# Decoder layer on one core: router product before the value products, two layer norms on ScalarE, the end of routing one iteration later

## The chip, the core and the metric

One core of a Trainium2 chip runs the whole program. Its engines work side by side, each through its own list of instructions, and wait for each other through semaphores: TensorE (PE in the rows; its weight loads are PEld), VectorE (DVE), ScalarE (ACT), GpSimd (POOL) and SyncE (SP), whose queue issues most of the DMAs. The metric is the device time of one launch in microseconds (us); lower is better.

## What is computed

A decoder layer on x of 8 x 512 tokens by 256 features, in fp32: self attention with 16 heads, cross attention with an additive score term, and a mixture of 8 experts of which each token takes two. Every part is followed by a layer norm.

```python
# self attention: 16 heads of 16, softmax, output projection, residual, layer norm with gamma and beta
x = _layernorm(x + _L0_attn_ref(x, wq, bq, wk, bk, wv, bv, wo, bo, gamma, beta))
# cross attention: one head of 256, scores + (b_risk + b_prio - b_impl) * fside, values of ctx
x = _layernorm(x + _L0_xattn_ref(x, ctx, ctx, fside, fside, fside, Wq, bq, Wk, bk, Wv, bv, ...))
# experts
router_logits = einsum('bth,eh->bte', x, router_w)
topk_values, topk_indices = top_k(router_logits, 2)
topk_weights = softmax(topk_values)
h1 = gelu(einsum('bth,efh->btef', x, w1) + b1)
expert_outputs = einsum('btef,ehf->bteh', h1, w2) + b2
x = _layernorm(x + sum(chosen expert_outputs * topk_weights))
```

## The kernel before

The 4096 tokens are 32 units of 128. A software pipeline goes over iterations n = -3 to 34, and in each iteration every engine works on several units at once: `front` (unit n+3: projections), `peak` (n+2: maxima of the scores), `row` (n+1), `soft` (n: exponentials and value products), `attn` (n-1: the end of self attention and its two norms), `cross` (n-2: cross attention) and `route` (n-3: last norm, router, choice of experts, scatter to DRAM). All seven are present in iterations 3 to 28. Iterations 29 to 34 drain the pipeline: no peaks after 29, no exponentials after 31.

An iteration has 16 slots, k = 0 to 15, written out by hand in the same order on every engine. At each even slot TensorE runs `scores`: four matmuls into `pm` (for the maxima, L763) and four into `pe_` (for the exponentials, L768). VectorE then takes the maxima of `pm` (L1133), and ScalarE the exponentials of `pe_` (L926). The next `scores` waits for both (`s_red`, `s_exp`). What an engine has to do besides stands in its `side` function (on VectorE `prompt`, ahead of the slot's maximum, and `side`, behind it). So the maximum of a slot can start only when all work that is written ahead of it on VectorE is done.

The lines that matter here:

- TensorE slot 0: L786 (last value products of self attention), L639 (Q and K projection, into bank `pz[:, 0]`). Slot 2: L645 (transposes of `x1`, wait for `s_x1`), L650 (V projection into `pz[:, 1]`). Slot 3: L659 (transposes of `ot` into `pv[:, 1]`), L665 (transposes of `pl` into `pz[:, 1]`; they wait until VectorE's L1034 has read the V projection there). Slot 8: L786 twice over (16 instructions of value products), then the router product L712 into `pv[:, 1]`, which waits until ScalarE's L858 has read the rows of maxima there. Slot 10: L717, L723; slot 11: L727 and L728, the counts of chosen experts, which need VectorE's `chosen`. Slot 14: L740.
- VectorE slot 0: L1006, then `x1`, the norm of self attention (L1011), then the maximum. Slot 1: L1019, the biases of Q and K. Slot 2: `pl`, the norm of cross attention (L1029), then the maximum. Slot 3: L1034, bias of V. Slot 8, behind the maximum: nine instructions from L1074 to L1088 that choose the experts. Slot 12, behind the maximum: twelve instructions from L1098 to L1112, the end of routing (gate weights, slot of each token in its expert's region). Slot 13: L1117 and statistics. Slot 15: L1054 (`y2`) and its statistics.
- ScalarE slot 1: L845 (`ot`), L901 (scaled side input). Slot 2: L863 (`x1t`), L868. Slot 3: L873 (`x2t`), L876 (second copy of `pl`). Slot 7: L858.
- GpSimd: `rstd` (L548) raises a variance to the power -1/2, once for each norm. L584 scatters the two copies of `pl` at slot 13. L561 and L563 split the maxima.
- SyncE: L422 stores `pl` into `sums` when `s_x2` rises.

After the pipeline comes the expert phase (71 tiles of 128 rows), and then the last layer norm.

## Time and profile before

| | before |
|---|---|
| median of 3 runs | 1461.67 us (1460.97 to 1463.3) |
| the profiled execution | 1459.03 us, of which the span of the trace is 1457.2 us |
| TensorE busy | 1292.8 us (89%) |
| VectorE busy | 853.1 us (59%) |
| ScalarE busy | 642.3 us (44%) |
| GpSimd busy | 398.1 us (27%) |

The busy shares are means over phases with different limits. The pipeline over units runs to about 890 us. From 901 us to 1411 us the expert phase keeps TensorE busy without a gap. The last layer norm takes the rest. A row of a timeline gives the start, the duration, the engine and line, the operation, the tiles that it writes and reads, and in brackets how long the engine sat idle before it and for whom.

### The profile page before, as it was taken

The page shows a single profiled execution, that of the slowest core. Times are in us where ns is not written, and L with a number is a line of the kernel's source. Part 1 is how long each engine was busy: PE and PEld are TensorE (multiplying, and loading weights), DVE is VectorE, ACT ScalarE, POOL GpSimd, SP SyncE. Part 2 cuts the span into 40 slices and gives each one's busy share as a digit, 9 for nine tenths or more (in the row PEclk, how much of TensorE's full clock was granted, in tenths as well). Part 3 has the DMA queues.
Part 4 walks back from the last instruction along what each step waited for, and adds up shares of the span by engine and source line. Part 5 has one row for each costly group of instructions (what it writes and reads, how often), then busy time and mean ns, then how long its engine had stood idle before and what let it go on. Part 6 is the DMA issues. An engine that isn't in the chain of part 4 may idle for free.

```text
span 1457.2 us, 29023 instructions
## 1 busy us (share of the span) xinstructions
PE 1292.8 (89%) x8862; PEld 899.0 (62%) x8863; DVE 853.1 (59%) x2341; ACT 642.3 (44%) x1387; POOL 398.1 (27%) x431
## 2 busy tenths in 40 slices
PE   3689999999989999999998974999999999999990
PEld 1335454454545454454544444999999999999980
DVE  2577887878787887878787644333333333333325
ACT  0056555565656555565656641333333333333322
POOL 3012232323223231323222323322222222222222
PEclk8699999999999999999999986999999999999995
DMA  4243323222222323222221562222222222222216
GB/s 141 81 144 107 94 75 99 76 88 87 83 94 79 97 75 104 71 91 85 82 86 61 201 240 87 45 36 37 35 37 37 39 34 38 37 36 36 36 19 234
DMA packets 93309, 119.04 MB, mean 82 GB/s; under 512 B 29760, under 2 KB 68928, under 8 KB 91040
## 3 DMA queue, kind: packets, MB, share of 16 engines
q1 hardware_dynamic: 79440, 98.79, 21.0%
q0 software_dynamic: 13776, 19.09, 7.5%
q8 instruction: 49, 0.80, 0.2%
q14 instruction: 44, 0.36, 0.1%
HBM read 59.62 MB, written 31.93 MB: 63 GB/s over the span
## 4 chain that ended last, share of the span: by engine, by line
PE 77%; DVE 13%; issue 5%; ACT 1%; POOL 1%; DMA 1%; SPq 0%; DVEq 0%; POOLq 0%; ACTq 0%
PE p_pv L827 17%; PE p_pm L763 9%; PE p_pm L814 9%; PE p_pe L814 9%; PE p_pv L786 8%; DVE b_nmx L1133 6%; PE p_pz L639 5%; PE p_pz L740 4%; PE p_pz L693 4%; PE p_pz L732 2%; PE p_pz L671 2%; PE p_pz L679 2%; PE p_pz L686 1%; PE p_pv L712 1%; DVE b_arena L1019 1%
## 5 line engine op out<-in xcount | busy, mean ns | idle before, releaser
L926 ACT ACTIVATE b_arena<-p_pe 128x1024 f32<-128x1024 f32 x256 | 262.0, 1023 | 271.0 <-PE p_pe L768 263.7
L1133 DVE TENSOR_REDUCE b_nmx<-p_pm 128x2 f32<-128x1024 f32 x256 | 311.8, 1218 | 70.8 <-PE p_pm L763 70.6
L827 PE MATMUL p_pv<-b_arena,b_kx 128*128 x1136 | 256.8, 379 | 0.0
L763 PE MATMUL p_pm<-b_halves 32*128 32x512 f32 x1024 | 192.3, 451 | 71.2 <-DVE b_nmx L1133 37.6
L610 POOL DMA_INDIRECT sums<-b_vx,b_kept x71 | 143.3, 2018 | 357.7 <-DVE b_vx L1205 318.3
L827 PEld LDWEIGHTS p_pv<-b_arena,b_kx 128*128 128x128 f32 x1136 | 210.6, 190 | 25.6
L1205 DVE SCALAR_TENSOR_TENSOR b_vx<-p_pv,b_kept,b_bw 128x256 f32<-128x256 f32 x71 | 34.4, 484 | 307.7 <-PE p_pv L827 229.7
L768 PE MATMUL p_pe<-b_halves 32*128 32x512 f32 x1024 | 188.5, 444 | 1.4 <-ACT b_arena L926 1.2
L763 PEld LDWEIGHTS p_pm<-b_halves 32*128 32x128 f32 x1024 | 79.3, 187 | 149.6 <-DVE b_nmx L1133 78.7
L548 POOL TENSOR_TENSOR b_rs<-b_ve,b_half 128x1 f32<-128x1 f32 x96 | 61.2, 637 | 369.2 <-DVE b_ve L978 368.2
L944 ACT ACTIVATE b_kx<-p_pm,b_b 128x128 f32<-128x128 f32 x288 | 82.1, 368 | 173.6 <-PE p_pm L814 173.6
L944 ACT ACTIVATE b_kx<-p_pe,b_b 128x128 f32<-128x128 f32 x280 | 79.8, 368 | 170.4 <-PE p_pe L814 170.4
L814 PE MATMUL p_pm<-b_x1t,b_arenaf 128*128 128x128 f32 x1152 | 136.8, 278 | 0.0
L814 PEld LDWEIGHTS p_pm<-b_x1t,b_arenaf 128*128 128x128 f32 x1152 | 133.9, 195 | 0.1
L814 PE MATMUL p_pe<-b_x2t,b_arenaf 128*128 128x128 f32 x1120 | 130.8, 275 | 0.0
L786 PE MATMUL p_pv<-b_arena 128*17 128x512 f32 x1024 | 129.0, 599 | 0.0
L814 PEld LDWEIGHTS p_pe<-b_x2t,b_arenaf 128*128 128x128 f32 x1120 | 127.8, 192 | 0.0
L1187 DVE COPY b_arenaf<-b_arena 128x2048 f32 x71 | 87.1, 1227 | 40.1 <-issue 34.8
L584 POOL DMA_INDIRECT sorted_x<-b_pl,b_slot x64 | 65.2, 1019 | 100.4 <-DVE b_pl L1111 90.7
L768 PEld LDWEIGHTS p_pe<-b_halves 32*128 32x128 f32 x1024 | 76.8, 183 | 7.6 <-ACT b_arena L926 5.9
L639 PE MATMUL p_pz<-b_arena 128*128 128x512 f32 x128 | 71.1, 683 | 10.8 <-POOL b_before L541 10.8
L567 POOL TENSOR_TENSOR b_arena<-b_arena 128x512 fp32r<-128x512 f32 x32 | 41.5, 1298 | 139.5 <-ACT b_arena L868 139.5
(154 smaller groups left out, 1682.1 us busy)
## 6 DMA issues: line engine op xcount, KB each, us to landing
b_halves<-b_arena SPq DMA_DIRECT2D x128, 128.0 KB
b_arena<-in_w SPq DMA_DIRECT2D x16, 1024.0 KB, 6.2
b_xg<-sorted_x SPq DMA_DIRECT2D x71, 129.0 KB, 2.0
b_halves<-b_arena SPq DMA_DIRECT2D x32, 256.0 KB
b_phi<-in_phi SPq DMA_DIRECT2D x32, 256.0 KB, 2.9
values<-b_arena SPq DMA_DIRECT2D x32, 136.0 KB, 1.7
b_arena<-values SPq DMA_DIRECT2D x128, 34.0 KB, 1.9
b_arena<-in_xt SPq DMA_DIRECT2D x32, 128.0 KB, 2.4
```

The costliest lines, as they stand in the source:

```text
L584: pool.indirect_dma_start(sorted_x, bass.IndirectOffsetOnAxis(ap=slot[:, g, c:c + 1], axis=0), pl[:, g, c, :], None, bounds_check=NE * REG ...
L610: pool.indirect_dma_start(sums, bass.IndirectOffsetOnAxis(ap=kept[:, t.r, 1:2].bitcast(U32), axis=0), yo[:, t.r % 2, :], None, bounds_chec ...
L639: last = nc.tensor.matmul(pz[:, 0, :], xt[:, front.r, e, :], wqkv[:, e, 0:2 * E], start=e == 0, stop=e == ET - 1)
L763: done = nc.tensor.matmul(pm[:, i, :], q[peak.r][r, j * P:j * P + P], k[peak.r][r, :], start=first, stop=last)
L768: done = nc.tensor.matmul(pe_[:, i, :], k[soft.r][r, j * P:j * P + P], q[soft.r][r, :], start=first, stop=last)
L786: nc.tensor.matmul(osum[OW * h:OW * h + VW, :], vs[:, u.r, h, jj * VW:jj * VW + VW], prob[:, (jj * HEADS + h) * S:(jj * HEADS + h + 1) * S ...
L814: last = nc.tensor.matmul(hbank[:, c // 4, (c % 4) * P:(c % 4) * P + P], w1f[:, t.r % 2, e * FF + c * P:e * FF + c * P + P], xT[:, e, :], ...
L827: last = nc.tensor.matmul(pv[:, o.r % 2, 0:E], hidden[o.r % 2][:, c * P:c * P + P], arena2[:, bass.ds(expert * (FC * E) + c * E, E)], star ...
L926: act.activation(prob[:, c0:c0 + 2 * S], pe_[:, :, :].rearrange("p a s -> p (a s)"), ACT.Exp, scale=0.25).then_inc(s_exp, 1)
L944: last = act.activation(hidden[t.r % 2][:, c * P:c * P + P], (pm, pe_)[t.r % 2][:, c // 4, (c % 4) * P:(c % 4) * P + P], ACT.Gelu, bias=b1 ...
L1133: dve.tensor_reduce(nmx[:, peak.r % 2, c0:c0 + NJ + 1:NJ], pm[:, :, :], AX.X, ALU.max, negate=True).then_inc(s_red, 1)
L1187: dve.tensor_copy(w1f[:, n.r % 2, :], w1[:, bass.ds(expert * (ET * FF), ET * FF)]).then_inc(s_fw, 1)
```

## The change

The norms `x1` and `pl` are computed by ScalarE instead of VectorE, as scale times input plus offset. GpSimd makes the offset: it negates the mean (L568 of the new file), takes the power as before and multiplies the two (`ofs`). `x1` stands at ScalarE's slot 0 ahead of L845, and both copies of `pl` at slot 1 behind L845 and ahead of L901; the copy at slot 3 (L876) goes away. On TensorE the router product moves from behind slot 8's value products to ahead of them, and the V projection of slot 2 ahead of the transposes of `x1`. Of the end of routing only the two instructions that read the counts in `pv[:, 1]` stay at slot 12; the other ten run at slot 1 of the next iteration, and the scatter on GpSimd at slot 5 of the next iteration (in the last unit at slot 13, as before). The transposes of `ot` at slot 3 now wait for the first two steps of the end of routing only.

```diff
+        def placed(k, early, route):
+
+            old = route.plus(-1)
+            if k == early and old.real() and old.off < UNITS - 1:
+                return old
+            if k == 13 and route.off == UNITS - 1:
+                return route
+            return None
...
+            def rstd_and_offset(which, ready, count, negated, rooted, done, n):
+                pool.wait_ge(ready, at(count - 1))
+                pool.tensor_tensor(nmean[:, which:which + 1], mv[:, which, 0:1], minus[:], ALU.mult).then_inc(negated, 1)
+                rstd(which, ready, count, rooted)
+                pool.wait_ge(negated, at(n))
+                pool.wait_ge(rooted, at(n))
+                pool.tensor_tensor(ofs[:, which:which + 1], nmean[:, which:which + 1], rs[:, which:which + 1], ALU.mult).then_inc(done, 1)
...
                 if route.real():
-                    rstd(2, s_l5, 5 * route.n + 5, s_rs5)
+                    rstd_and_offset(2, s_l5, 5 * route.n + 5, s_nm5, s_rs5, s_of5, route.n + 1)
...
                     if k == 14 and attn.real():
-                        rstd(1, s_l2, 5 * attn.n + 5, s_rs2)
+                        rstd_and_offset(1, s_l2, 5 * attn.n + 5, s_nm1, s_rs2, s_of1, attn.n + 1)
...
-                    if k == 13 and route.real():
-                        pool.wait_ge(s_rd, at(7 * route.n + 7))
-                        pool.wait_ge(s_pl2, at(route.n + 1))
-                        g = route.r % 2
+                    late = placed(k, 5, route)
+                    if late:
+                        pool.wait_ge(s_rd, at(7 * late.n + 7))
+                        pool.wait_ge(s_pl2, at(late.n + 1))
+                        g = late.r % 2
                         pool.nop(nofuse=True)
                         for c in range(2):
                             pool.indirect_dma_start(sorted_x, bass.IndirectOffsetOnAxis(ap=slot[:, g, c:c + 1], axis=0),
...
+                if k == 2 and front.real():
+                    bank(1, s_q32, 2 * front.n + 2)
+                    for e in range(ET):
+                        last = nc.tensor.matmul(pz[:, 1, 0:E], xt[:, front.r, e, :], wqkv[:, e, 2 * E:3 * E], start=e == 0, stop=e == ET - 1)
+                    last.then_inc(s_pvv, 1)
                 if k == 2 and cross.real():
                     pe.wait_ge(s_x1, at(cross.n + 1))
                     bank(0, s_x1te, cross.n + 1)
                     for e in range(ET):
                         last = nc.tensor.transpose(pz[:, 0, e * P:e * P + P], x1[:, cross.r % 2, e * P:e * P + P], identf[:])
                     last.then_inc(s_x1t, 1)
-                if k == 2 and front.real():
-                    bank(1, s_q32, 2 * front.n + 2)
-                    for e in range(ET):
-                        last = nc.tensor.matmul(pz[:, 1, 0:E], xt[:, front.r, e, :], wqkv[:, e, 2 * E:3 * E], start=e == 0, stop=e == ET - 1)
-                    last.then_inc(s_pvv, 1)
                 if k == 3 and attn.real():
                     pe.wait_ge(s_ot, at(attn.n + 1))
                     if row.real():
                         pe.wait_ge(s_mrow, at(row.n))
                     if route.real() and not route.first():
-                        pe.wait_ge(s_rd, at(7 * route.n))
+                        pe.wait_ge(s_rd, at(7 * route.n - 5))
                     for c in range(NJ):
...
+            def router(route, row, attn):
+
+                if route.real():
+                    pe.wait_ge(s_x2te, at(route.n + 1))
+                    if row.real():
+                        pe.wait_ge(s_mrow, at(row.n + 1))
+                    elif attn.real():
+                        pe.wait_ge(s_c, at(attn.n + 1))
+                    else:
+                        pe.wait_ge(s_rd, at(7 * route.n - 5))
+                    for e in range(ET):
+                        last = nc.tensor.matmul(scores8, x2t[:, e, :], rw[:, e, :], start=e == 0, stop=e == ET - 1)
+                    last.then_inc(s_rt, 1)
...
+                    if k == 8:
+                        router(st_["route"], st_["row"], st_["attn"])
...
+                if k == 0 and cross.real():
+                    act.wait_ge(s_of1, at(cross.n + 1))
+                    if not cross.among_first(2):
+                        act.wait_ge(s_x1t, at(cross.n - 1))
+                        act.wait_ge(s_l5, at(5 * cross.n - 8))
+                    act.activation(x1[:, cross.r % 2, :], z1[:], ACT.Identity, bias=ofs[:, 1:2], scale=rs[:, 1:2]).then_inc(s_x1, 1)
+                if k == 1 and route.real():
+                    g = route.r % 2
+                    act.wait_ge(s_of5, at(route.n + 1))
+                    if not (route.among_first(2)):
+                        old = route.plus(-2)
+                        uses = 2 * old.b + old.r // 2
+                        act.wait_ge(s_x2d[g], at(16 * uses + 16))
+                        act.wait_ge(s_sc[g], at(32 * uses + 32))
+                    for c, done in ((0, s_x2), (1, s_pl2)):
+                        act.activation(pl[:, g, c, 0:E], y2[:], ACT.Identity, bias=ofs[:, 2:3], scale=rs[:, 2:3]).then_inc(done, 1)
...
-                if k == 3 and route.real():
-                    act.wait_ge(s_x2, at(route.n + 1))
-                    act.activation(pl[:, route.r % 2, 1, 0:E], pl[:, route.r % 2, 0, 0:E], ACT.Copy).then_inc(s_pl2, 1)
...
-                if k == 0 and cross.real():
-                    dve.wait_ge(s_rs2, at(cross.n + 1))
-                    if not cross.among_first(2):
-                        dve.wait_ge(s_x1t, at(cross.n - 1))
-                    dve.tensor_scalar(x1[:, cross.r % 2, :], z1[:], mv[:, 1, 0:1], rs[:, 1:2], ALU.subtract, ALU.mult).then_inc(s_x1, 1)
...
-                if k == 2 and route.real():
-                    g = route.r % 2
-                    dve.wait_ge(s_rs5, at(route.n + 1))
-                    if not (route.among_first(2)):
-                        old = route.plus(-2)
-                        uses = 2 * old.b + old.r // 2
-                        dve.wait_ge(s_x2d[g], at(16 * uses + 16))
-                        dve.wait_ge(s_sc[g], at(32 * uses + 32))
-                    dve.tensor_scalar(pl[:, g, 0, 0:E], y2[:], mv[:, 2, 0:1], rs[:, 2:3], ALU.subtract, ALU.mult).then_inc(s_x2, 1)
...
+                    if not cross.first():
+                        dve.wait_ge(s_pl2, at(cross.n))
...
+                    if not attn.first():
+                        dve.wait_ge(s_x1, at(attn.n))
...
                 if k == 12 and route.real():
-                    g = route.r % 2
-                    c0 = 7 * route.n
-                    dve.wait_ge(s_e2, at(route.n + 1))
-                    dve.tensor_scalar(gate[:, 2:3], gate[:, 1:2], 1.0, None, ALU.add).then_inc(s_rd, 1)
                     dve.wait_ge(s_pf, at(route.n + 1))
                     dve.tensor_tensor(base[:], prefix, cnt[:], ALU.add).then_inc(s_rd, 1)
-                    dve.wait_ge(s_rd, at(c0 + 2))
+                    dve.tensor_tensor(cnt[:], cnt[:], totals, ALU.add).then_inc(s_rd, 1)
+                late = placed(k, 1, route)
+                if late:
+                    g = late.r % 2
+                    c0 = 7 * late.n
+                    dve.wait_ge(s_e2, at(late.n + 1))
+                    dve.tensor_scalar(gate[:, 2:3], gate[:, 1:2], 1.0, None, ALU.add).then_inc(s_rd, 1)
+                    dve.wait_ge(s_rd, at(c0 + 3))
                     dve.reciprocal(pl[:, g, 0, E:E + 1], gate[:, 2:3]).then_inc(s_rd, 1)
                     for c in range(2):
                         last = dve.tensor_tensor_reduce(out=ohb[:, c, :], in0=oh[:, c, :], in1=base[:], scale=1.0, scalar=0.0,
                                                         op0=ALU.mult, op1=ALU.add, accum_out=slotf[:, c:c + 1])
                     last.then_inc(s_rd, 1)
-                    dve.tensor_tensor(cnt[:], cnt[:], totals, ALU.add).then_inc(s_rd, 1)
                     dve.wait_ge(s_rd, at(c0 + 5))
                     dve.tensor_copy(slot[:, g, :], slotf[:])
                     dve.tensor_tensor(pl[:, g, 1, E:E + 1], gate[:, 1:2], pl[:, g, 0, E:E + 1], ALU.mult).then_inc(s_rd, 1)
...
```

TensorE, slot 8 of an iteration. `b_rw` and `b_x2t` are the router's operands, `p_pv<-b_arena` the value products. Before:

```order
L768 MATMUL p_pe<-b_halves 128x512
L786 MATMUL p_pv<-b_arena 17x512 x8
L712 MATMUL p_pv<-b_rw,b_x2t 128x8 x2
L763 MATMUL p_pm<-b_halves 128x512
L768 MATMUL p_pe<-b_halves 128x512
```

Now:

```order
L795 MATMUL p_pe<-b_halves 128x512
L767 MATMUL p_pv<-b_rw,b_x2t 128x8 x2
L816 MATMUL p_pv<-b_arena 17x512 x8
L790 MATMUL p_pm<-b_halves 128x512
L795 MATMUL p_pe<-b_halves 128x512
```

The router product has changed places with the value products.

VectorE, from slot 0 to slot 3. `TENSOR_REDUCE` is the maximum of a slot. Before:

```order
L1006 TENSOR_TENSOR b_vx<-p_pz,b_bvx 128x256
L1011 TENSOR_SCALAR b_x<-b_z,b_mv,b_rs 128x256
L1133 TENSOR_REDUCE b_nmx<-p_pm 128x2
L1019 TENSOR_TENSOR b_arena<-p_pz,b_arena 128x4x4x16 x2
L1029 TENSOR_SCALAR b_pl<-b_y,b_mv,b_rs 128x256
L1133 TENSOR_REDUCE b_nmx<-p_pm 128x2
L1034 TENSOR_TENSOR b_arena<-p_pz,b_arena 128x16x16
```

Now:

```order
L1056 TENSOR_TENSOR b_arena<-p_pz,b_arena 128x4x4x16 x2
L1135 TENSOR_SCALAR b_gate<-b_gate 128x1
L1137 RECIPROCAL b_pl<-b_gate 128x1
L1139 ISA b_ohb,b_slotf<-b_oh,b_base 128x8
L1139 ISA b_slotf 128x1
L1139 ISA b_ohb,b_slotf<-b_oh,b_base 128x8
L1139 ISA b_slotf 128x1
L1143 CAST b_slot<-b_slotf 128x2
L1144 TENSOR_TENSOR b_pl<-b_gate,b_pl 128x1
L1145 CAST b_pl<-b_ids 128x2
L1146 TENSOR_SCALAR b_ids<-b_ids 128x2
L1167 TENSOR_REDUCE b_nmx<-p_pm 128x2
```

Both norms have left, and the end of routing stands between L1019 (now L1056) and the maximum of slot 2.

TensorE, slots 2 and 3. Before:

```order
L768 MATMUL p_pe<-b_halves 128x512
L645 MATMUL p_pz<-b_identf,b_x 128x128 x2
L650 MATMUL p_pz<-b_arena 128x256 x2
L659 MATMUL p_pv<-b_identf,b_ot 128x128 x4
L665 MATMUL p_pz<-b_identf,b_pl 128x128 x2
L763 MATMUL p_pm<-b_halves 128x512
```

Now:

```order
L795 MATMUL p_pe<-b_halves 128x512
L668 MATMUL p_pz<-b_arena 128x256 x2
L674 MATMUL p_pz<-b_identf,b_x 128x128 x2
L683 MATMUL p_pv<-b_identf,b_ot 128x128 x4
L689 MATMUL p_pz<-b_identf,b_pl 128x128 x2
L790 MATMUL p_pm<-b_halves 128x512
```

The V projection has gone ahead of the transposes of `x1`; the transposes of `pl` are still last.

## Rows read from the trace of the kernel before

**Rows 1.** Busy times by stretch, one middle iteration: window, its length, then busy us (instructions).

```profile
490.52:515.74 25.22, 23.18 (x170) 12.54 (x170) 20.26 (x56) 14.63 (x25) 6.97 (x10) 1.00 0.28 87
```

**Rows 2.** The same view for four slot pairs of one iteration.

```profile
483.37:486.85 3.48, 2.66 (x17) 1.77 (x18) 3.20 (x19) 1.02 (x1) 1.44 (x2) 1.00 0.04 17
...
490.41:493.64 3.23, 2.79 (x21) 1.86 (x20) 2.63 (x5) 1.86 (x3) 0.43 (x1) 1.00 0.12 41
...
499.81:502.86 3.05, 3.05 (x30) 1.19 (x30) 2.39 (x5) 2.31 (x4) 0.00 (x0) 1.00 0.34 83
502.86:505.80 2.94, 2.27 (x20) 1.64 (x20) 2.53 (x11) 1.71 (x3) 0.00 (x0) 1.00 0.68 213
```

**Rows 3.** Timeline, TensorE, same iteration: start us, us, instruction, idle before it.

```profile
493.31 0.41 PE L665 MATMUL p_pz<-b_identf,b_pl 128*128 128x128 f32 x2 [0.17 <-DVE b_arena L1034]
...
502.31 0.61 PE L712 MATMUL p_pv<-b_rw,b_x2t 128*128 128x8 f32 x4
...
505.80 0.50 PE L763 MATMUL p_pm<-b_halves 32*128 32x512 f32 x1 [0.68 <-DVE b_nmx L1133]
```

**Rows 4.** Timeline, VectorE, same stretch.

```profile
483.23 0.14 DVE L1098 TENSOR_SCALAR b_gate<-b_gate 128x1 f32<-128x1 f32 x1
...
484.20 0.48 DVE L1117 SCALAR_TENSOR_TENSOR b_z<-b_z,b_rs,b_xb 128x256 f32<-128x256 f32 x1
...
485.53 1.22 DVE L1133 TENSOR_REDUCE b_nmx<-p_pm 128x2 f32<-128x1024 f32 x1
...
486.85 0.48 DVE L1054 SCALAR_TENSOR_TENSOR b_y<-p_pz,b_sum,b_x 128x256 f32<-128x256 f32 x1
...
488.51 0.41 DVE L1011 TENSOR_SCALAR b_x<-b_z,b_mv,b_rs 128x256 f32<-128x256 f32 x1
...
490.52 0.76 DVE L1019 TENSOR_TENSOR b_arena<-p_pz,b_arena 128x256 f32<-128x256 f32 x2 [0.47 <-PE p_pz L639]
...
491.51 1.22 DVE L1133 TENSOR_REDUCE b_nmx<-p_pm 128x2 f32<-128x1024 f32 x1
492.74 0.42 DVE L1034 TENSOR_TENSOR b_arena<-p_pz,b_arena 128x256 f32<-128x256 f32 x1
494.48 1.23 DVE L1133 TENSOR_REDUCE b_nmx<-p_pm 128x2 f32<-128x1024 f32 x1 [1.32 <-PE p_pm L763]
...
502.96 0.17 DVE L1074 COPY b_lg<-p_pv 128x8 f32<-128x8 f32 x1 [0.73 <-PE p_pv L712]
...
504.52 1.22 DVE L1133 TENSOR_REDUCE b_nmx<-p_pm 128x2 f32<-128x1024 f32 x1
...
507.32 1.22 DVE L1133 TENSOR_REDUCE b_nmx<-p_pm 128x2 f32<-128x1024 f32 x1
```

**Rows 5.** Timeline, ScalarE, same stretch.

```profile
488.71 0.60 ACT L845 ACTIVATE b_ot<-p_pv 128x512 f32<-128x512 f32 x1
...
491.28 1.02 ACT L926 ACTIVATE b_arena<-p_pe 128x1024 f32<-128x1024 f32 x1 [1.36 <-PE p_pe L768]
...
499.91 0.59 ACT L858 ACTIVATE b_mrow<-p_pv 8x512 f32<-8x512 f32 x1 [1.08 <-PE p_pv L701]
```

**Rows 6.** Groups by line, ScalarE: copy in the iterations, scaled form at the end.

```profile
L876 ACT ACTIVATE b_pl<-b_pl 128x256 f32<-128x256 f32 x23 | 9.4, 410 | 0.0
...
L955 ACT ACTIVATE b_arena<-b_arena,b_fnb,b_frs 128x256 f32<-128x256 f32 x16 | 8.7, 593 | 33.3 <-DVE b_fnb L1233 33.3
```

**Rows 7.** Groups by line and form, GpSimd: instruction, count, busy us, mean ns.

```profile
L548 POOL TENSOR_TENSOR b_rs<-b_ve,b_half 128x1 f32<-128x1 f32 x71 | 45.4, 639 | 265.4 <-DVE b_ve L978 264.8
...
L563 POOL TENSOR_TENSOR b_mx<-b_nmx,b_mx 128x16 fp32r<-128x16 f32 x24 | 5.6, 233 | 1.9
```

**Rows 8.** Timelines of the drain: ScalarE after the last peaks, VectorE at the last unit.

```profile
814.83 0.71 ACT L901 ACTIVATE b_arenaf<-b_phi,b_coef 128x512 f32<-128x512 f32 x1
...
866.50 0.41 DVE L1011 TENSOR_SCALAR b_x<-b_z,b_mv,b_rs 128x256 f32<-128x256 f32 x1 [0.76 <-POOL b_rs L548]
```

**Rows 9.** Timeline, TensorE, early iterations.

```profile
39.89 1.22 PE L763 MATMUL p_pm<-b_halves 32*128 32x512 f32 x4 [1.35 <-DVE b_nmx L1133]
```

More of the change, by code:

```diff
@@ L183, in build_decoder @@
         rs = sb("rs", [P, 3], F32)
+        nmean = sb("nmean", [P, 3], F32)
+        ofs = sb("ofs", [P, 3], F32)
+        minus = sb("minus", [P, 1], F32)
         x1 = sb("x1", [P, 2, E], F32)
@@ L524, in _ @@
         def _(pool):
-            for t, v in ((identf, 0.0), (identb, 0.0), (before, 1.0), (onesb, 1.0), (half, -0.5)):
+            for t, v in ((identf, 0.0), (identb, 0.0), (before, 1.0), (onesb, 1.0), (half, -0.5), (minus, -1.0)):
                 pool.memset(t[:], v).then_inc(s_k, 1)
@@ L702, in side @@
                     last.then_inc(s_mt, 1)
-                if k == 8 and route.real():
-                    pe.wait_ge(s_x2te, at(route.n + 1))
-                    if row.real():
-                        pe.wait_ge(s_mrow, at(row.n + 1))
-                    elif attn.real():
-                        pe.wait_ge(s_c, at(attn.n + 1))
-                    else:
-                        pe.wait_ge(s_rd, at(7 * route.n))
-                    for e in range(ET):
-                        last = nc.tensor.matmul(scores8, x2t[:, e, :], rw[:, e, :], start=e == 0, stop=e == ET - 1)
-                    last.then_inc(s_rt, 1)
                 if k == 10 and attn.real():
```

6 lines of the change are left out of this document (5 added, 1 removed).

## The prediction

> **What bounds the kernel now.** I read the busy times by stretch first. A full iteration takes 25.22 us and TensorE is busy for 23.18 of them, at a granted clock of 1.00 [rows 1]. So in the pipeline TensorE's own work is the floor and 2.04 us of each iteration are waits. The same view by pairs of slots says where they are [rows 2]: 0.82 in slots 14 and 15 (3.48 less 2.66), 0.67 in slots 10 and 11 (2.94 less 2.27), 0.44 in slots 2 and 3 (3.23 less 2.79). The timeline of TensorE names who ends them. The `scores` of slot 12 waits 0.68 for VectorE's maximum, the transposes of `pl` 0.17 for VectorE's L1034 [rows 3]. The timeline of VectorE shows why [rows 4]: the maximum of slot 10 starts at 504.52, since the choice of experts stands ahead of it and itself waits 0.73 for the router product, and from there to slot 0's maximum VectorE works without a gap. The expert phase has no part in this.
>
> **Router product first.** In slot 8 `scores` starts at 499.81 [rows 2] and takes 0.66 us. ScalarE's copy of the rows of maxima ends at 499.91 + 0.59 = 500.50 [rows 5], which hid behind the value products and now does not: the product starts at about 500.60, so 0.13 is added, and slots 8 and 9 take 3.18 instead of 3.05. The product takes 0.61 [rows 3], and the choice may begin at 501.25. It must follow the maximum of slot 8, which ends near 502.2, so the choice ends 1.56 later (504.52 less 502.96 [rows 4]), at 503.75. The maximum of slot 10 then waits for its own matmuls. Without work ahead, a maximum starts 0.84 behind its `scores` (494.48 against 493.64 [rows 2, 4]), here 502.99 + 0.84 = 503.83. It ends at 505.05. TensorE needs 2.27 for slots 10 and 11 [rows 2], until 505.25. The wait goes, and 0.68 is saved.
>
> **Slot 12.** From the maximum of slot 10 to that of slot 12 VectorE needs 2.80 (504.52 to 507.32 [rows 4]). Now it runs from 503.83 to 506.63 and ends at 507.85. TensorE, from 505.25, gets to `scores` of slot 14 at 507.90, which is 2.65 instead of 2.79.
>
> **End of routing out of slot 12.** In VectorE's timeline it takes 0.97 (483.23 to 484.20 [rows 4]). Two instructions stay, about 0.20. Slot 14's maximum comes at 507.76 + 0.20 + 1.33 (484.20 to 485.53 [rows 4]) = 509.29 and ends at 510.51. TensorE's own 2.66 [rows 2] ends at 510.56, so the next `scores` starts at about 510.60: 2.70 instead of 3.48. Slots 8 to 15 take 3.18 + 2.26 + 2.65 + 2.70 = 10.79 instead of 12.26, so 1.47 is saved.
>
> **Slots 0 and 1.** TensorE is bound by its own work there, for 3.56 (486.85 to 490.41 [rows 2]). `x1` leaves VectorE (0.41 [rows 4]), but slot 0's maximum was in time already: worth nothing here.
>
> **Slots 2 and 3 pay some back.** The end of routing now stands between L1019 and the maximum of slot 2. I reckon its ten instructions at 0.91: the 0.97 less 0.06 for the one that no longer separates them. Before, L1019 to that maximum took 0.99, of which 0.32 was `pl` [rows 4]. Now it takes 0.67 + 0.91 = 1.58. L1034 waited for the V projection behind the maximum (1.23 from its start to L1034's); with the projection first that is 1.13. So L1034 comes 0.59 - 0.10 = 0.49 later, and I take 0.47. The transposes of `pl` wait for it before and after. The V projection's new place therefore doesn't help TensorE: it is ready early and then idles about 1.05 us for L1034 instead of 0.17. Slots 2 and 3 take 3.70 instead of 3.23.
>
> **What must stay hidden.** ScalarE: a copy of this size takes 0.41, the form with scale and bias from SBUF 0.59 [rows 6], about 0.50 in a row. Three are added between slot 0's exponential and slot 2's, which starts after an idle 1.36 [rows 5], and the copy at slot 3 goes. The chain is `x1`, L845, two `pl`, L901: L845 started 1.86 behind slot 0's `scores` (488.71), so ScalarE is free at 1.86 + 0.50 + 0.50 + 1.00 + 0.61 = 4.47, against a start of the exponential at 4.43 (491.28). It just fits. If it does not, there is room behind it: the exponential lasts 1.02 [rows 5] and must end before `scores` of slot 4, at 3.56 + 3.70 = 7.26, which leaves 1.8, or some 1.5 with the copies that follow it. GpSimd: the power takes 0.64, a small multiply 0.23 [rows 7]. For `pl` the power starts 1.50 behind L1054 and the offset is there at 1.50 + 0.64 + 0.10 + 0.23 = 2.47; ScalarE asks for it at 2.86. The negated mean comes before that. The scatter at slot 5 has nothing behind it on GpSimd until slot 11, and its source buffer is written again only two iterations after `pl`; SyncE's store of `pl` comes sooner than before, ahead of its wait for L1034's `s_q32`. All this costs nothing, and if the cover were gone, each 0.1 us an iteration would be 2.6 us.
>
> Here a rule speaks against the change. The trace says that the norm is dearer on ScalarE, 0.59 against 0.41 [rows 4, 6]. The Trainium skill, "ScalarE: Activation LUTs", Rules for kernel authors, says to do adds and multiplies on VectorE. The trace agrees for one instruction; by that rule `pl` stays ahead of slot 2's maximum and the gain would be 0.32 x 25 = 8 us less.
>
> **Drain.** In iterations 30 to 32 no maxima are left and ScalarE sets the pace: L901 follows its predecessor without idle time [rows 8], and the exponential follows L901. Three norms of 0.50 enter this chain, partly against time won by the earlier statistics: I take 1.45 for each of three, 4.4. In iteration 33, `x1` waited 0.76 for GpSimd, which was busy with the scatter [rows 8]. That wait goes, but L863 now queues behind `pl` and L901: nothing. At the last unit the extra multiply and the slower first copy are bare: 0.4. Sum 4.8 us.
>
> **The sum.** Slots 8 to 15 gain in iterations 3 to 28: 26 x 1.47 = 38.2. Iteration 29 has no projection and gives about 0.65 + 0.33 = 1.0. Slots 2 and 3 lose in iterations 4 to 28: 25 x 0.47 = 11.8. The drain loses 4.8. Net gain 38.2 + 1.0 - 11.8 - 4.8 = 22.6 us. The profiled execution took 1459.03 us (span 1457.2), 2.6 below the median of the runs, 1461.67; on the execution the sum gives 1436.4, on the median 1439.1. I predict **1439**.
>
> **Rivals.**
> - *Less is paid back* (chance 0.15). The other placements cost less than reckoned: the moved end of routing is shorter on the path, or the drain hides the norms. For it speaks that TensorE's wait at L665 was only 0.17; against it, that VectorE's chain is counted from its own rows. With neither cost the time is 1461.7 - 38.2 - 1.0 = 1422.5; with half of them 1431, which is still the forecast's case. I take 1425 for this one.
> - *ScalarE becomes the bound at the turn of the iteration* (0.15). It has to take five instructions in order, and two of them wait for GpSimd. If offset or norms come 2 us late, 0.5 is bare in each iteration: 13 us, 1452. For it speaks the exact fit above; against it the 1.5 us behind it.
> - *The router's move does not do what it says* (0.05). If slot 10's maximum still starts late, because the copy of the maxima holds the product back, the 0.68 stays and the 0.13 is paid: 26 x 0.68 = 17.7 less, 1457.
> - *TensorE's clock falls in the new gap* (0.05, slower). The place is slots 2 and 3, idle for 1.05 in one piece. Early in the kernel, after an idle 1.35, four matmuls of `scores` take 1.22 [rows 9], against 0.66 later: the lower of the two levels, 1.2 GHz. If the slots 4 to 9 behind the gap ran so, some 5.8 us of matmuls would take twice as long: 26 x (5.8 - 1.0) = 125 more, 1586. It decides from 1 us of matmuls an iteration at half clock, which eats the gain. Against it: gaps of 0.82 and 0.68 in the same iteration left the clock at 1.00, and the share of idle time falls from 8% to some 5%.
>
> **Range and chances.** The forecast, about 1431 to 1448, has 0.60. The range reaches to the first two rivals, 1425 to 1452. It leaves out the clock, most of the router's case, and the tails. A measurement of this kernel can tell 0.2% (2.9 us). Faster by more than that: 0.92, with the forecast, the first two rivals and half of the third; within it 0.03; slower 0.05.
>
> **What would show it.** Right: an iteration of 24.2 us; no wait of `scores` at slot 12, slot 14's pair near 2.7; a wait near 1 us of the transposes of `pl` for the bias of V, the largest left; ScalarE's exponential of slot 2 within 0.1 us behind its matmuls; the drain some 5 us longer. Wrong: that exponential late and `scores` of slot 4 waiting for ScalarE; VectorE's chain in slot 1 longer than 0.91; a granted clock under 1.00 between 160 and 780 us.

## The result and the profile after

The changed kernel takes 1444.07 us (median of 4 runs, 1442.09 to 1446.84), the kernel before 1461.32 in the same comparison. The ratio is 0.9881, with a 95% interval of 0.9861 to 0.9901: a gain of 17.3 us where 22.6 was forecast, inside the range of 1425 to 1452. From the page of the changed kernel, its span, the busy times and the shares of the chain of work that ended last:

```profile
span 1445.0 us, 29247 instructions
...
PE 1304.2 (90%) x8862; PEld 907.2 (63%) x8863; DVE 829.4 (57%) x2277; ACT 680.2 (47%) x1451; POOL 420.7 (29%) x560
...
PE 82%; DVE 10%; issue 3%; DMA 2%; ACT 1%; SPq 1%; POOL 0%; POOLq 0%; ACTq 0%; DVEq 0%
```

The profiled execution took 1446.84, its span is 12.2 us shorter than that of before (1457.2). To see where the time went I cut each trace at three points: the first bias of Q and K (L1019, now L1056) in iteration 3, the same in iteration 28, and the first matmul of the experts. All later runs are in the table too. The kernel before ran again beside each set of later runs, with medians of 1459.3 (first four experiments), 1460.6 (next four) and 1458.7 us (last four), so medians from different sets can differ by 2 to 3 us without a cause in the kernels.

| kernel | median, us | to iteration 3 | one iteration | iterations 3 to 28 | drain | rest |
|---|---|---|---|---|---|---|
| before | 1461.3 | 137.2 | 25.23 | 630.8 | 133.1 | 556.1 |
| changed | 1444.1 | 141.1 | 24.13 | 603.5 | 145.1 | 555.3 |
| changed, second set of runs | 1442.2 | 138.0 | 24.14 | 603.5 | 145.0 | 555.1 |
| norms on VectorE in the drain | 1438.2 | 137.1 | 24.14 | 603.6 | 135.1 | 554.7 |
| end of routing at slot 3 | 1420.6 | 138.7 | 23.38 | 585.4 | 138.0 | 555.8 |
| both of these | 1411.0 | 138.7 | 23.38 | 585.4 | 127.7 | 555.5 |
| drain filled with matmuls | 1437.8 | 136.3 | 24.14 | 603.6 | 140.7 | 555.3 |
| before, router first only | 1443.7 | 136.9 | 24.54 | 614.0 | 132.7 | 555.8 |
| router late | 1459.0 | 136.2 | 24.82 | 620.8 | 144.0 | 555.4 |
| norms on VectorE | 1444.4 | 141.1 | 24.46 | 611.3 | 137.4 | 555.1 |
| end of routing at slot 12 | 1448.6 | 136.0 | 24.20 | 605.8 | 148.7 | 555.6 |
| V projection back | 1446.2 | 141.4 | 24.13 | 603.9 | 144.1 | 555.3 |
| start filled with matmuls | 1436.5 | 129.2 | 24.14 | 603.5 | 144.2 | 555.3 |
| both, and start filled | 1403.2 | 129.6 | 23.38 | 585.3 | 126.0 | 554.6 |

The medians are of 4 runs (10 for the late router), the stretches of the one traced execution of each. "One iteration" is the median length of the 25 between the first two cuts. A few of them are up to 0.4 longer and the first is often shorter, so 25 times this number is not quite the stretch beside it. The column "to iteration 3" differs by up to 5 us between kernels whose work up to there is nearly the same (even between the two traces of the changed kernel by 3.1), so I judge an edit by the stretch that it touches and read the medians beside it.

So the full iterations gave 27.4 us, the drain took back 12.0 of them, and 3.9 went to the start in this trace. The pairs of slots of one iteration, busy us of each engine (those of slots 4 and 6, 2.65 and 3.51 long, left out), in answer to [rows 1, 2]:

```profile
478.82:482.45 3.63, 2.79 (x22) 1.90 (x22) 2.97 (x14) 2.83 (x5) 0.56 (x1) 1.00 0.10 36
...
488.61:491.81 3.20, 3.10 (x31) 1.20 (x30) 2.94 (x10) 2.31 (x4) 0.00 (x0) 1.00 0.40 92
491.81:494.00 2.19, 2.19 (x22) 1.64 (x18) 2.06 (x6) 1.11 (x2) 0.00 (x0) 1.00 0.65 216
494.00:496.73 2.73, 2.73 (x23) 1.11 (x21) 2.56 (x8) 1.62 (x2) 0.75 (x1) 1.00 0.50 159
496.73:499.38 2.65, 2.65 (x17) 1.77 (x17) 2.45 (x8) 1.02 (x1) 0.93 (x3) 1.00 0.00 0
499.38:502.95 3.57, 3.57 (x22) 1.12 (x22) 2.71 (x6) 2.67 (x5) 1.31 (x5) 1.00 0.02 5
sum 24.13, PE 23.11 PEld 12.58 DVE 19.53 ACT 15.79 POOL 7.72; mean PE 2.89 PEld 1.57 DVE 2.44 ACT 1.97 POOL 0.96
```

The lengths in order of slots 2, 8, 10, 12, 14 and 0 are 3.63, 3.20, 2.19, 2.73, 2.65 and 3.57; the prediction had 3.70, 3.18, 2.26, 2.65, 2.70 and 3.56. TensorE's timeline has lost the wait of [rows 3] at slot 12 (494.00) and the 0.82 of [rows 2] behind slot 14 (499.38), and has one large wait left, for the bias of V:

```profile
482.11 0.41 PE L689 MATMUL p_pz<-b_identf,b_pl 128*128 128x128 f32 x2 [0.84 <-DVE b_arena L1062]
...
494.00 0.49 PE L790 MATMUL p_pm<-b_halves 32*128 32x512 f32 x1
...
499.38 0.46 PE L790 MATMUL p_pm<-b_halves 32*128 32x512 f32 x1
```

VectorE's timeline, in answer to [rows 4]. The end of routing takes 479.60 to 480.42, 0.82, between L1056 and the maximum of slot 2; the choice of experts (490.96) now follows slot 8's maximum directly, 2.35 behind its `scores`:

```profile
478.93 0.75 DVE L1056 TENSOR_TENSOR b_arena<-p_pz,b_arena 128x256 f32<-128x256 f32 x2 [0.79 <-PE p_pz L663]
479.60 0.14 DVE L1135 TENSOR_SCALAR b_gate<-b_gate 128x1 f32<-128x1 f32 x1
...
480.42 1.22 DVE L1167 TENSOR_REDUCE b_nmx<-p_pm 128x2 f32<-128x1024 f32 x1
481.55 0.41 DVE L1062 TENSOR_TENSOR b_arena<-p_pz,b_arena 128x256 f32<-128x256 f32 x1
...
490.96 0.15 DVE L1104 COPY b_lg<-p_pv 128x8 f32<-128x8 f32 x1
...
492.64 1.23 DVE L1167 TENSOR_REDUCE b_nmx<-p_pm 128x2 f32<-128x1024 f32 x1
```

ScalarE's at the turn of the iteration, in answer to [rows 5]:

```profile
501.20 0.59 ACT L893 ACTIVATE b_x<-b_z,b_ofs,b_rs 128x256 f32<-128x256 f32 x1
501.69 0.59 ACT L874 ACTIVATE b_ot<-p_pv 128x512 f32<-128x512 f32 x1
502.17 1.08 ACT L903 ACTIVATE b_pl<-b_y,b_ofs,b_rs 128x256 f32<-128x256 f32 x2
503.15 0.71 ACT L943 ACTIVATE b_arenaf<-b_phi,b_coef 128x512 f32<-128x512 f32 x1
503.81 1.02 ACT L968 ACTIVATE b_arena<-p_pe 128x1024 f32<-128x1024 f32 x1
```

The chain `x1`, `ot`, two `pl`, side input has no gap, and the exponential of slot 2 starts at 503.81, 0.86 behind its `scores`, where it had been 0.87. It fits to within 0.1, as reckoned.

### The profile page after: what moved, and what is told of

Same layout as the page of the kernel before. It is cut to its first block, busy times and chain, and to the rows that moved or that the text cites. A ratio compares the mean times of both kernels' runs of the same rounds, so it can differ in the third digit from the quotient of the medians.

```text
span 1445.0 us, 29247 instructions
## 1 busy us (share of the span) xinstructions
PE 1304.2 (90%) x8862; PEld 907.2 (63%) x8863; DVE 829.4 (57%) x2277; ACT 680.2 (47%) x1451; POOL 420.7 (29%) x560
## 4 chain that ended last, share of the span: by engine, by line
PE 82%; DVE 10%; issue 3%; DMA 2%; ACT 1%; SPq 1%; POOL 0%; POOLq 0%; ACTq 0%; DVEq 0%
PE p_pv L856 17%; PE p_pm L790 11%; PE p_pm L843 9%; PE p_pe L843 9%; PE p_pv L815 8%; PE p_pz L663 5%; PE p_pz L717 4%; PE p_pz L753 4%; DVE b_nmx L1167 4%; PE p_pz L695 3%; PE p_pz L745 2%; PE p_pz L730 2%; PE p_pz L703 2%; DVE b_arena L1056 1%; PE p_pz L710 1%
## 5 line engine op out<-in xcount | busy, mean ns | idle before, releaser
L843 PE MATMUL p_pm<-b_x1t,b_arenaf 128*128 128x128 f32 x1152 | 136.2, 277 | 0.0
L663 PE MATMUL p_pz<-b_arena 128*128 128x512 f32 x128 | 71.8, 689 | 10.9 <-POOL b_before L557 10.9
## 6 DMA issues: line engine op xcount, KB each, us to landing
b_halves<-b_arena SPq DMA_DIRECT2D x128, 128.0 KB
values<-b_arena SPq DMA_DIRECT2D x32, 136.0 KB, 1.7
b_arena<-in_xt SPq DMA_DIRECT2D x32, 128.0 KB, 2.3
```

The source lines that it names most:

```text
L663: last = nc.tensor.matmul(pz[:, 0, :], xt[:, front.r, e, :], wqkv[:, e, 0:2 * E], start=e == 0, stop=e == ET - 1)
L843: last = nc.tensor.matmul(hbank[:, c // 4, (c % 4) * P:(c % 4) * P + P], w1f[:, t.r % 2, e * FF + c * P:e * FF + c * P + P], xT[:, e, :], ...
```

## The experiments

Theory 1, the one that I held before the experiments, is: the router's move is what gains in slots 8 to 15; VectorE's ten instructions in slot 1 are what makes TensorE wait in slot 2; and in the drain the norms lengthen ScalarE's chain, and the longer waits bring TensorE's clock down.

**Norms on VectorE in the drain.** `[...] and not peak.real()` stands for iterations 30 and later.

```diff
+                if k == 0 and cross.real() and not peak.real():
+                    dve.wait_ge(s_rs2, at(cross.n + 1))
...
+                    dve.tensor_scalar(x1[:, cross.r % 2, :], z1[:], mv[:, 1, 0:1], rs[:, 1:2], ALU.subtract, ALU.mult).then_inc(s_x1, 1)
...
-                if k == 0 and cross.real():
+                if k == 0 and cross.real() and peak.real():
                     act.wait_ge(s_of1, at(cross.n + 1))
...
```

> The changed kernel, but from iteration 30 on (no maxima left) VectorE computes both norms and ScalarE the second copy of pl, as before the change; GpSimd makes no offsets there. In the changed kernel the stretch from the last L1056 to the first expert matmul took 145.3 us against 133.3 before. Theory 1 (the norms on ScalarE's chain lengthen the drain and the longer waits bring TensorE's clock down): the stretch comes back to 131 to 134 us, and the time to about 1432. Rival (the drain was longer for another reason, such as the weight loads of the expert phase or the moved scatter): the stretch stays above 141, the time at 1440 or more. The iterations before stay at 24.13.

The drain fell from 145.1 to 135.1, the median from 1444.1 to 1438.2; the iterations before stayed. The stretch is a little above the 131 to 134 expected, the median 6 above the 1432. First the drain of the changed kernel, ScalarE in iteration 30 and what TensorE waits for there:

```profile
790.61 1.09 ACT L903 ACTIVATE b_pl<-b_y,b_ofs,b_rs 128x256 f32<-128x256 f32 x2
791.60 0.71 ACT L943 ACTIVATE b_arenaf<-b_phi,b_coef 128x512 f32<-128x512 f32 x1
792.21 1.01 ACT L968 ACTIVATE b_arena<-p_pe 128x1024 f32<-128x1024 f32 x1
...
793.27 0.73 PE L795 MATMUL p_pe<-b_halves 32*128 32x512 f32 x4 [1.57 <-ACT b_arena L968]
```

Before, in iteration 30:

```profile
814.34 0.60 ACT L845 ACTIVATE b_ot<-p_pv 128x512 f32<-128x512 f32 x1
814.83 0.71 ACT L901 ACTIVATE b_arenaf<-b_phi,b_coef 128x512 f32<-128x512 f32 x1
815.44 1.01 ACT L926 ACTIVATE b_arena<-p_pe 128x1024 f32<-128x1024 f32 x1
```

Without idle time, `x1`, `ot`, two `pl` and the side input now stand ahead of the exponential, where it had been `ot` and the side input. From the exponential of slot 0 to that of slot 2 it is 3.49 instead of 2.10, in iteration 30 and in iteration 31. Then the granted clock (third number from the end) in windows of 10 us. Before:

```profile
820.00:830.00 10.00, 9.79 (x64) 4.61 (x63) 5.21 (x31) 6.17 (x12) 0.73 (x1) 1.00 0.81 302
```

Changed:

```profile
790.00:800.00 10.00, 8.43 (x42) 4.97 (x40) 1.55 (x12) 7.08 (x14) 4.07 (x8) 0.83 0.96 369
800.00:810.00 10.00, 9.67 (x64) 5.07 (x66) 4.97 (x25) 6.07 (x9) 1.68 (x4) 1.00 0.41 146
810.00:820.00 10.00, 8.21 (x43) 4.54 (x44) 2.69 (x16) 7.02 (x13) 4.36 (x7) 0.73 0.45 144
820.00:830.00 10.00, 10.00 (x49) 4.69 (x47) 2.89 (x14) 4.53 (x9) 0.00 (x0) 0.75 0.22 71
```

With the norms on VectorE there:

```profile
790.00:800.00 10.00, 9.78 (x65) 5.34 (x63) 2.91 (x14) 6.80 (x13) 1.03 (x2) 1.00 0.91 308
...
810.00:820.00 10.00, 9.88 (x67) 4.89 (x65) 3.59 (x17) 6.62 (x13) 1.11 (x2) 1.00 0.66 231
```

Before, the clock was 1.00 up to 860 us, the end of iteration 31 and some us more (behind that it falls in every kernel, 0.75 and less here). In the changed kernel it fell in iterations 30 and 31, to 0.83, 0.73 and 0.75 in three of these windows, and with this edit it is 1.00 again up to the end of iteration 31. What that does to a matmul is in TensorE's timelines. The query projection and the cross scores, before (iteration 31):

```profile
836.26 1.16 PE L671 MATMUL p_pz<-b_x1t,b_arenaf 128*128 128x128 f32 x8
...
838.66 1.88 PE L693 MATMUL p_pz<-b_kx,b_qxt 128*128 128x512 f32 x4
```

and changed (iteration 31, the same lines under their new numbers):

```profile
816.38 2.08 PE L695 MATMUL p_pz<-b_x1t,b_arenaf 128*128 128x128 f32 x8
...
820.39 3.62 PE L717 MATMUL p_pz<-b_kx,b_qxt 128*128 128x512 f32 x4
```

1.16 has become 2.08, and 1.88 has become 3.62: the lower level, 1.2 instead of 2.4 GHz. Theory 1 holds as far as the norms go: without them the drain is short and the clock stays up. The rival needed a drain above 141. That the norms alone bring the clock down does not follow from this run; the next ones bear on it.

**The drain filled.** Extra matmuls in iterations 30 and 31, on the changed kernel:

```diff
+                    if k in (1, 3) and soft.real() and not peak.real():
+                        pe.wait_ge(s_red, 8 * UNITS)
+                        for i in range((k + 1) // 2):
+                            nc.tensor.matmul(pm[:, i, :], identf[:], kx[:, 0:S], start=True, stop=True)
```

> The changed kernel with extra matmuls of 128x512 on TensorE in iterations 30 and 31, one behind slot 1 and two behind slot 3, into the bank of the maxima, which nobody reads any more; their results are not used. They fill TensorE's wait for ScalarE. Theory 1 (the clock is part of the loss: 0.73 and 0.75 granted between 810 and 830 us): the clock stays at 1.00 up to iteration 31, the matmuls of the drain take half as long, and 4 to 6 us come back, 1439; the ScalarE chain itself stays. Rival (the clock follows something else than TensorE's gaps, or costs nothing): 1444 or, with the added work bare, 1447.

```profile
810.00:820.00 10.00, 9.89 (x58) 4.86 (x57) 2.19 (x12) 6.09 (x12) 0.93 (x1) 1.00 0.44 148
```

The clock is 1.00 in both iterations (1.00 in all windows from 780 to 830 us), and with more work the drain is shorter, 140.7 instead of 145.1. The norms stayed where they were, so these 4.4 us are the clock's. They are a lower bound, since the added matmuls are bare: the step from the exponential of slot 2 to that of slot 4 is 2.61 with them and 1.92 in the changed kernel's iteration 30, which makes 1.4 us in two iterations.

**End of routing at slot 3.**

```diff
-                late = placed(k, 1, route)
+                late = placed(k, 3, route)
```

> The changed kernel with the end of routing at slot 3 of the next iteration, behind the bias of V (L1062 there), instead of slot 1. Theory 1 (VectorE's ten instructions in slot 1 are what holds the transposes of pl back): L1062 comes 0.76 earlier, TensorE's wait there falls from 1.0 to about 0.25, an iteration from 24.13 to about 23.37, and the time by 25 x 0.76 = 19 to about 1425. VectorE was idle for 1.32 ahead of slot 4's maximum, so the 0.9 fit there. Rival (the transposes of pl wait for ScalarE's norms): 24.13 and 1444.

An iteration takes 23.38, as expected, and the median is 1420.6, below the 1425 expected. The transposes of `pl` follow their predecessors without a wait, and in 514 us of full iterations TensorE is now busy for 507.3:

```profile
469.19 0.41 PE L689 MATMUL p_pz<-b_identf,b_pl 128*128 128x128 f32 x2
...
186.00:700.00 514.00, 507.29 (x3651) 276.55 (x3644) 431.06 (x1188) 346.27 (x593) 169.55 (x308) 1.00 0.31 93
```

The drain is shorter too, by 7.1, which I had not expected. Most of that is the clock. It does not fall in iterations 30 and 31, though the norms are still on ScalarE and TensorE waits 1.57 for the exponential there as in the changed kernel:

```profile
784.00:794.00 10.00, 7.98 (x52) 4.55 (x48) 4.01 (x21) 7.16 (x12) 5.42 (x11) 1.00 0.27 80
```

The lengths from slot 0's exponential of iteration 30 to the last exponential put the parts in order. They are 35.11 us before and 43.65 in the changed kernel. With the end of routing at slot 3 they are 38.01, with the norms on VectorE as well 35.27, both with the clock at 1.00. So in these two iterations the norms on ScalarE cost 2.7 by themselves, and the lower clock 5.6.

**Both.** The two edits together.

> Both edits of the two runs before it together: norms on VectorE from iteration 30 on, end of routing at slot 3. Theory 1: the two gains add up, 12 + 19, to about 1413. If they have a cause in common (both through the clock, say), less than 20 together, 1425.

1411.0, ratio to before 0.9663 (0.9621 to 0.9706). The gains add up in the stretches: 23.38 an iteration and a drain of 127.7, where 145.1 less 10.0 less 7.1 makes 128.0.

**Router first only.** The kernel before with `router` called ahead of the value products of slot 8.

```diff
...
                     if k % 2 == 0:
                         scores(k // 2, peak, soft)
+                    if k == 8:
+                        router(st_["route"], st_["row"], st_["attn"])
                     u = soft if k else st_["attn"]
```

> The kernel before with one part of the change: the router product ahead of slot 8's value products. Norms, V projection and end of routing as before. Theory 1 (counted with the step lengths that the changed kernel showed): slots 8 and 10 take 3.20 and 2.19, slot 12 2.73, slot 14 3.42, the rest as before, so an iteration takes 24.50 instead of 25.23, and the drain has no loss: 26 x 0.73 = 19 us, about 1441 where the kernel before takes 1460. The router's move alone would be worth as much as the whole change. Rival (the moves help only together, since VectorE stays full from slot 10 to slot 0 and passes the wait on to slot 14): 25.0 or more, 1454.

```profile
501.54 0.46 PE L766 MATMUL p_pm<-b_halves 32*128 32x512 f32 x1 [0.82 <-issue]
```

24.54 an iteration, no loss in the drain (132.7), 1443.7, ratio 0.9897 (0.9874 to 0.9919): this part alone is worth what the whole change is worth. The wait of 0.82 at slot 14's end is untouched, as in [rows 2], and the rival (the wait is only passed on) falls.

**Router late.** The changed kernel with the router product behind the value products of slot 8 again.

```diff
                 for k in range(16):
                     if k % 2 == 0:
                         scores(k // 2, peak, soft)
-                    if k == 8:
-                        router(st_["route"], st_["row"], st_["attn"])
...
+                    if k == 8:
+                        router(st_["route"], st_["row"], st_["attn"])
                     side(k, st_)
```

> The changed kernel without the router's move: product behind slot 8's value products as before. Theory 1: slots 8 to 15 take 3.05 + 2.94 + 2.79 + 2.66 = 11.44 instead of 10.77, an iteration 24.80 instead of 24.13, and the time goes up by 26 x 0.67 = 17, to about 1461: no gain over the kernel before. Rival (with the end of routing out of slot 12 VectorE has room and the late router costs little): 24.2 to 24.4, 1446 to 1450.

```profile
499.29 0.49 PE L790 MATMUL p_pm<-b_halves 32*128 32x512 f32 x1 [0.67 <-DVE b_nmx L1167]
```

The 0.67 at slot 12 is back, an iteration takes 24.82, and the time is 1459.0, ratio 0.9995 (0.9985 to 1.0005): without the router's move nothing that can be measured is left of the gain. The other parts still shorten the full iterations by 10.0 us (620.8 against 630.8), and the drain takes 10.9 back.

**Norms on VectorE everywhere.** As in the first experiment, without the condition on the iteration.

> The changed kernel with both norms back on VectorE in all iterations (and the second copy of pl on ScalarE), router first and end of routing at slot 1. Theory 1: the norm of pl stands ahead of slot 2's maximum again, L1062 comes 0.32 later, an iteration takes 24.45 (25 x 0.32 = 8 us more), while the drain gets back its 10 to 12 us: 1440 to 1442, so moving the norms was worth nothing or less. Rival (ScalarE's norms save more than 0.32 an iteration, through slot 0): 24.8 or more, 1450.

```profile
486.55 0.41 PE L695 MATMUL p_pz<-b_identf,b_pl 128*128 128x128 f32 x2 [1.17 <-DVE b_arena L1085]
```

24.46 an iteration: TensorE waits 1.17 in slot 2 instead of 0.84. The drain is 137.4, and in iteration 30 the clock falls once, though no norm is on ScalarE:

```profile
800.00:810.00 10.00, 9.21 (x34) 5.24 (x34) 2.10 (x8) 5.08 (x11) 2.35 (x3) 0.66 0.79 298
```

So the norms are not the only thing that decides about the clock: it stayed up with them on ScalarE (end of routing at slot 3) and fell with them on VectorE (end of routing at slot 1). Which of the waits ahead of iteration 30 tips it, no run shows. ScalarE's norms gain 611.3 - 603.5 = 7.8 in the full iterations and cost 145.1 - 137.4 = 7.7 in the drain, so they are worth nothing as they stand. The median, 1444.4, is that of the changed kernel, 2 to 4 above the 1440 to 1442 expected.

**End of routing at slot 12.**

```diff
-                late = placed(k, 1, route)
+                late = route if k == 12 and route.real() else None
...
-                    late = placed(k, 5, route)
+                    late = route if k == 13 and route.real() else None
```

> The changed kernel with the end of routing back in slot 12 of the same iteration (counts first), scatter at slot 13. Theory 1: slots 14 and 15 take 3.42 instead of 2.65, slots 2 and 3 2.87 instead of 3.63: an iteration stays at 24.1 to 24.2 and the time at 1444, so that moving the end of routing to slot 1 shifts a wait and saves nothing. Rival (as the prediction had it, 0.78 of slot 14 against 0.47 paid back): 24.4, 1451.

```profile
494.61 1.22 DVE L1167 TENSOR_REDUCE b_nmx<-p_pm 128x2 f32<-128x1024 f32 x1
...
495.93 0.46 PE L790 MATMUL p_pm<-b_halves 32*128 32x512 f32 x1 [0.82 <-issue]
```

24.20 an iteration: the wait of 0.82 is at slot 14's end instead of 0.84 at slot 2. The profile names nobody for it, but VectorE's maximum of slot 14 ends at 495.83, 0.10 ahead. In the full iterations the move to slot 1 shifts a wait from one place to another and gains 0.07 an iteration. The time is 4.6 higher than the changed kernel's all the same, which the expectation missed: 2.3 in the iterations, and 3.6 in the drain, which is 148.7. So the move is worth something after all, in the drain.

**V projection back** behind the transposes of `x1` (the seven lines of the diff undone).

> The changed kernel with the V projection behind the transposes of x1 again, as before the change. Theory 1 (the bias of V waits for VectorE's maximum, not for the projection, so this part is worth nothing): an iteration stays at 24.13 to 24.2 and the time within 1 us of the changed kernel. Rival (the order matters, since the transposes of x1 wait for L1056 and hold the projection back): up to 0.3 an iteration, 24.4, 7 us more.

```profile
480.55 0.41 PE L669 MATMUL p_pz<-b_identf,b_x 128*128 128x128 f32 x2 [0.27 <-DVE b_arena L1056]
...
482.83 0.41 PE L689 MATMUL p_pz<-b_identf,b_pl 128*128 128x128 f32 x2 [0.57 <-DVE b_arena L1062]
```

24.13: nothing in the full iterations. The 0.27 that TensorE waits for L1056 comes back, and the wait for the bias of V shrinks by the same, 0.84 to 0.57. The median is not within 1 us as expected: 1446.2, against 1442.2 for the changed kernel in the same set of runs. The traces differ by 3.4 us ahead of iteration 3 (141.4 and 138.0), where this edit changes next to nothing.

**The start filled,** on the changed kernel:

```diff
+                    if peak.real() and not soft.real() and k % 2 == 0 and k > 4:
+                        nc.tensor.matmul(pe_[:, 0, 0:384], identf[:], wqkv[:, 0, 0:384], start=True, stop=True)
```

> The changed kernel with one extra matmul of 128x384 behind the side work of slots 6, 8, 10, 12 and 14 in iterations -2 and -1, into a bank that is not in use yet; the results are not read. In five traces of kernels that are the same up to there, the time to the start of iteration 3 was 136.0 to 141.2 us, with the clock of TensorE at 0.50 or near 1.00 between 31 and 36 us. Theory (the gaps of 1.35 us between scores in these iterations keep the clock low, and how low differs from run to run; this is the spread of the runs): the clock rises earlier, iteration 3 starts at 130 to 134, and the runs lie closer together, at about 1437. Rival (the clock there has nothing to do with the gaps): 136 to 141 as before, or later by the added work.

These are ten matmuls in all. Windows of 5 us in the start, changed kernel:

```profile
41.00:46.00 5.00, 2.31 (x10) 1.00 (x8) 2.45 (x2) 0.00 (x0) 0.00 (x0) 0.50 0.47 145
```

and with the extra matmuls:

```profile
41.00:46.00 5.00, 4.17 (x18) 2.21 (x20) 2.97 (x6) 0.00 (x0) 0.21 (x1) 1.00 0.26 79
```

Iteration 3 starts at 129.2, 7 to 12 us earlier than in the twelve traces without them (136.0 to 141.4), with the clock at 1.00. The median is 1436.5, against 1442.2 for the changed kernel in the same set. The start's length goes with the clock in all fourteen traces. The window from 15 to 135 us, first trace of the changed kernel and with the extra matmuls:

```profile
15.00:135.00 120.00, 91.57 (x502) 43.01 (x504) 69.09 (x97) 39.33 (x58) 16.15 (x25) 0.77 0.33 106
15.00:135.00 120.00, 96.90 (x603) 46.69 (x602) 77.79 (x115) 48.16 (x73) 21.03 (x36) 0.93 0.34 114
```

Where this mean is 0.83, iteration 3 starts at 136.0 to 137.2; at 0.82 (the second trace of the changed kernel) it is 138.0, at 0.80 138.7, at 0.77 141.1 to 141.4, and at 0.93 it is 129.2 and 129.6. The runs did not come closer together (1434.08 to 1439.57). Two of them had a mean granted clock of 0.964 over the whole span and took 1434, two had 0.958 and took 1439, so what still varies between them shows in the clock too; in which stretch stays open, as only one run is traced.

**The second set of runs of the changed kernel.**

> The changed kernel, unchanged, in the same session as the three runs ahead of it, as their reference. 24.13 an iteration, a drain near 142.7, and a start between 136 and 141: 1441 to 1446. If its drain or its iterations differ from the first trace, the differences drawn from that trace were chance.

1442.17 (1440.85 to 1443.39), ratio 0.988 (0.986 to 0.990). Iterations and drain are the first trace's to 0.1 (the drain of 142.7 that I expected was not what the first trace had); only the start differs, 138.0 instead of 141.1. So at least 3.1 of the 3.9 us lost at the start in the first trace are no effect of the change, and five other traces of kernels that are the same up to there start iteration 3 at 136.0 to 138.7.

**All that helped.**

> Norms on VectorE from iteration 30 on, end of routing at slot 3, and the extra matmuls of iterations -2 and -1: all that helped in the runs before it. Theory: 23.38 an iteration, drain as in the run with both edits, start as in the run with the extra matmuls alone; 1405, against 1411 without them.

1403.22 (1397.36 to 1408.73), ratio 0.9629 (0.9586 to 0.9671), 39 us faster than the changed kernel in the same set of runs (1442.17). The four runs form two pairs, 1397 and 1409, with a mean granted clock of 0.973 or 0.974 and of 0.962.

## The prediction, step by step

**Router product first, slots 8 to 11: right.** 3.20 and 2.19 against 3.18 and 2.26; the 0.13 for the copy of the maxima is there (3.20 against 3.05). That this is the part which carries the change I did not say; the runs with the router alone and without it show it.

**Slots 12 to 15: right.** 2.73 + 2.65 against 2.65 + 2.70. But the 0.78 booked for slot 14 is paid back in slot 2 almost whole, since the ten instructions are as long there. With the end of routing at slot 12 the iteration is 24.20, so the move itself gives 0.07. That slots 2 and 3 lost only about half of it (0.40) comes from the norm of `pl` leaving slot 2 (0.33, the run with the norms on VectorE). The prediction added the two up to 0.47 and did not price them apart.

**Slots 2 and 3: right.** 3.63 against 3.70, a wait of 0.84 against 1.05; the ten instructions take 0.82, not 0.91. The 0.32 for `pl` is read from VectorE's timeline of before, 491.19 to 491.51; its row stands in none of the groups:

```profile
491.19 0.41 DVE L1029 TENSOR_SCALAR b_pl<-b_y,b_mv,b_rs 128x256 f32<-128x256 f32 x1
```

An iteration is 24.13 where 24.2 was forecast. Between the cuts at iterations 3 and 28 lie 25 gains and 24 losses of the sum, 25 x 1.47 - 24 x 0.47 = 25.5 us, and 27.4 were gained.

**The V projection: right,** worth nothing in the full iterations.

**ScalarE and GpSimd hidden: right** in the full iterations. The exponential starts 0.86 behind `scores`.

**The rule on VectorE and ScalarE.** The page "ScalarE: Activation LUTs" of the Trainium skill, Rules for kernel authors, would have left the norms on VectorE. In the full iterations the measurement decides against it, by 0.33 an iteration; where ScalarE sets the pace, in the drain, it decides for it, by 7.7 us.

**The drain: wrong.** This is the term that failed: "I take 1.45 for each of three, 4.4", in sum 4.8. Iteration 29 gives 1.0 of it back, and the rest of iteration 28, which lies in the same stretch, gives 1.47 and takes 0.47, so the sum has the drain 2.8 longer. It grew by 12.0. The chain that I named is there and of the size named in two of its three places, 1.39 in iteration 30 and in iteration 31. What the term left out is the clock: TensorE waits 1.57 for ScalarE at a thinner load, the clock falls, and the matmuls behind it take nearly twice as long. That is 5.6 us in iterations 30 and 31. In iterations 32 to 34 the drain grew by another 4.7, where the sum had 1.45 and 0.4. Taking the norms away there gives 3.0 of these back; the clock is low in much of these iterations in every kernel, and what part of the 4.7 it has stays open. The prediction had the mechanism of the clock, but as a rival in slots 2 and 3 of the full iterations, where it stayed at 1.00, and not in the drain, where the waits were longer. Filling the gaps gave 4.4 back, taking the norms away 10.0, moving the end of routing 7.1. Since the last of these left the norms on ScalarE, the fall of the clock cannot be put down to them alone.

**The total: within the range, in part by luck.** The drain came out 9.2 worse than the sum had it, the full iterations 1.9 better. In the median 5.3 of the difference is left (17.3 against 22.6), which the range had room for, though none of its terms stood for this.

**The rivals.** Less paid back: hardly in slots 2 and 3 (0.40 instead of 0.47), and the drain cost more, not less. ScalarE as the bound at the turn of the iteration: no, only in the drain, where it was so before. The router's move without effect: no. The clock: not in the full iterations, where the rival had it, but in the drain.

## What to carry to other kernels

Price the parts of a change apart, and each against the part next to it. In the full iterations the router's move gave 0.69 us an iteration of 1.10, the norms 0.33, the end of routing 0.07, as it only moved a wait, and the V projection nothing. The drain then took back what the norms gave, so that in the total the router's move alone was worth the whole change. When work moves off a critical engine, look for a slot where that engine is idle, and not only for one where nobody was seen waiting: two slots further on, the same ten instructions were worth another 18 us in the full iterations and 7 in the drain. And where a pipeline drains, cost the edit again with the engine that sets the pace there, and price a longer gap on TensorE at up to double the matmuls behind it.
